# Bidirectional recurrence feeding a SiLU-gated FFN: the gain 1-d² moved into the exponent, two batches' results moved off VectorE

**Profile.** How to read it: one execution, slowest core, us unless ns; L and a number is a source line. 1 busy time by engine, 2 the same in 40 slices (tenths; PEclk the granted TensorE clock), 3 DMA queues, 4 the chain that set the end, 5 groups by cost and what they waited for, 6 DMA issues and landing times.

```text
span 68.0 us, 890 instructions
## 1 busy us (share of the span) xinstructions
PE 45.4 (67%) x284; PEld 39.6 (58%) x284; DVE 57.2 (84%) x90; ACT 51.1 (75%) x85; POOL 16.6 (24%) x21
## 2 busy tenths in 40 slices
PE   0030000009999196999999599999999699998600
PEld 0020000006788195887799488789998499987300
DVE  0029999999898999999999999999999795899900
ACT  3448579999998999976999999499799961944000
POOL 3002000000000004999000699910004200490000
PEclk9999999999999999999999999999999999999999
DMA  0698998999998000000000040000400000000062
GB/s 0 201 179 221 386 406 346 411 298 359 356 366 330 4 10 0 0 0 0 0 5 0 5 164 0 0 0 0 154 0 0 0 0 10 0 0 0 10 228 90
DMA packets 2887, 7.71 MB, mean 113 GB/s; under 512 B 448, under 2 KB 704, under 8 KB 2880
## 3 DMA queue, kind: packets, MB, share of 16 engines
q1 hardware_dynamic: 2592, 7.34, 31.2%
q10 hardware_dynamic: 288, 0.27, 1.2%
HBM read 4.34 MB, written 1.05 MB: 79 GB/s over the span
## 4 chain that ended last, share of the span: by engine, by line
DVE 62%; issue 10%; PE 8%; ACT 7%; DMA 5%; POOL 2%; DVEq 1%
DVE ek L374 13%; DVE fwd L368 12%; DVE hdn L427 9%; DMA chan<-chan_in 5%; PE gu L552 5%; DVE y_hi L409 4%; DVE res L450 4%; PE gu L535 3%; DVE bonus L392 3%; DVE prod L412 3%; DVE h_lo L436 2%; DVE den L389 2%; DVE rest L415 2%; DVE bonus L399 2%; ACT fwd L258 2%
## 5 line engine op out<-in xcount | busy, mean ns | idle before, releaser
L569 PE MATMUL dn<-hdn,wd 128*128 128x256 f32 (+1 forms) x64 | 14.9, 386 | 1.5 <-DVE hdn L427 1.5
L569 PEld LDWEIGHTS dn<-hdn,wd 128*128 128x128 f32 (+1 forms) x64 | 11.7, 189 | 4.0 <-DVE hdn L427 1.0
L552 PE MATMUL gu<-y_hi,wgu_hi 128*128 128x256 f32 x84 | 11.7, 295 | 0.5 <-DVE y_hi L409 0.5
L278 ACT ACTIVATE sg<-gu,gu_scale 128x256 f32<-128x256 f32 (+1 forms) x24 | 9.9, 471 | 2.7 <-PE gu L552 2.7
L552 PEld LDWEIGHTS gu<-y_hi,wgu_hi 128*128 128x128 f32 x84 | 10.8, 197 | 1.8 <-DVE y_hi L409 0.9
L427 DVE SCALAR_TENSOR_TENSOR hdn<-gu,gu_scale,sg 128x256 f32<-128x256 f32 (+1 forms) x24 | 10.5, 475 | 1.1 <-ACT sg L278 1.0
L552 PE MATMUL gu<-y_lo,wgu_hi 128*128 128x256 f32 x88 | 11.1, 282 | 0.0
L535 PE MATMUL gu<-y_hi,wgu 128*128 128x256 f32 x8 | 4.1, 671 | 10.3 <-DVE y_hi L409 10.3
L552 PEld LDWEIGHTS gu<-y_lo,wgu_hi 128*128 128x128 f32 x88 | 10.7, 188 | 0.0
L374 DVE TENSOR_TENSOR_SCAN ek<-dk,fwd 128x1028 f32<-128x1028 f32 (+1 forms) x5 | 9.3, 1865 | 0.3 <-ACT fwd L258 0.3
L368 DVE TENSOR_TENSOR_SCAN fwd<-dk,ek 128x1028 f32<-128x1028 f32 (+1 forms) x5 | 9.4, 1872 | 0.2
(11 more groups left out here) (61 smaller groups left out, 68.9 us busy)
## 6 DMA issues: line engine op xcount, KB each, us to landing
wgu<-wgu_in SPq DMA_DIRECT2D x2, 704.0 KB, 8.7
wgu_hi<-wgu SPq DMA_DIRECT2D x2, 704.0 KB, 4.8
k<-k_in SPq DMA_DIRECT2D x4, 256.0 KB, 5.3
x<-x_in SPq DMA_DIRECT2D x4, 256.0 KB, 6.5
wd<-wd_in SPq DMA_DIRECT2D x1, 768.0 KB, 6.2
wd_hi<-wd SPq DMA_DIRECT2D x1, 768.0 KB, 4.0
out<-res SPq DMA_DIRECT2D x2, 256.0 KB, 2.4
out<-res ACTq DMA_DIRECT2D x1, 256.0 KB, 2.9
```

Source lines behind the costliest of these rows:

```text
L278: nc.scalar.activation(sg[0:rows, j], gu[j][0:rows, 0], ACT.Silu, scale=gu_scale[0:rows, b, j:j + 1]).then_inc(sg_s, 1)
L552: last = nc.tensor.matmul(gu[j][:, s], w_gu[:, c, 2 * j + s], as_read(part[:, b % 2, c]), start=first and s == 0 and c == 0, stop=final an ...
L569: last = nc.tensor.matmul(dn[:, c], wd[0:rows, j, c * P:(c + 1) * P], hdn[0:rows, b % 2, j], start=j == 0 and c == 0, stop=j == NF and c = ...
```

**Timings so far.**

| what | before |
|---|---|
| median of 3 runs | 70.26 us (70.02 to 70.46) |
| the profiled execution: time, span | 69.83 us, 68.0 us |
| granted TensorE clock | full throughout |
| busy: VectorE (DVE), ScalarE (ACT), TensorE (PE), GpSimd (POOL) | 57.2 (84%), 51.1 (75%), 45.4 (67%), 16.6 (24%) us |
| chain of waits, share of the span | VectorE 62%, issue 10%, TensorE 8%, ScalarE 7%, DMA 5%, GpSimd 2% |
| VectorE scans, 128x1028 | 2.3 us each |
| ScalarE's scaling of the forward sums | 8 x 0.72 us |
| ScalarE's table loads | 1.28 us each |
| hidden products on VectorE | 24 in 10.5 us |

**Computes.**

```python
decay = exp(-exp(w))[None, :] * (0.5 + 0.5 * tf)         # per batch and channel
ek = exp(minimum(k, 30.0));  ekv = ek * v
# forward and backward: a = a * decay + ekv_t ; b = b * decay + ek_t  -> nf, df, nb, db
euk = exp(minimum(u + k, 30.0))
num = nf + nb - ekv + euk * v
den = df + db - ek + euk
y = sigmoid(x) * (num / maximum(den, 1e-08)) * (0.8 + 0.2 * tf)
g = (y @ gate_w.T) * gate_s
h = silu(g) * ((y @ up_w.T) * up_s)
out = x + (h @ down_w.T) * down_s
```

**Change tried.** Since the recurrence is linear, the factor 1-d² on the forward sums can be put into what is summed. For batches 1 to 3 ScalarE computes `log_gain = ln(1-d²)` once (8 numbers per partition) and adds it as the bias of the exponential that makes `ek`, now in two halves, as the bias is per block and channel. The backward scan then reads the forward sums as they are. At the turn, the seam between rows, the decay of the last step is replaced by d/sqrt(1-d²) (`edge4`, from `root`), which GpSimd writes at the ends of the rows in `dk`. Batch 0 keeps the scaling. The sum `dn` of batches 0 and 1 is scaled by ScalarE into `down_scaled`, and GpSimd adds `x`; VectorE makes the results of batches 2 and 3 only. The tanh of a batch moves ahead of a table load, and the last stores change queues.

```diff
+            def row_ends(b):
+                nc.gpsimd.tensor_scalar(
+                    dk[:, b, 1:2 * ROW + 1].rearrange("p (c s t) -> p c s t", c=HC, s=2)[:, :, :, T - 1],
+                    edge4[:, :, b:b + 1].broadcast_to([P, HC, 2]), 0.25, 1.0, ALU.mult, ALU.mult).then_inc(ends_s, 1)
+            def result(b):
+                pool.wait_ge(x_in_s[b], 16)
+                pool.wait_ge(dscaled_s, HC * (b + 1))
+                nc.gpsimd.tensor_tensor(res[:, b % 2], down_scaled[:, :, :], x[:, b], ALU.add).then_inc(res_p, 1)
...
+            pool.wait_ge(root_s, 1)
+            nc.gpsimd.tensor_tensor(edge4[:, :, :], root[:, :, :], decay4[:, :, :], ALU.mult).then_inc(edge_s, 1)
+            pool.wait_ge(edge_s, 1)
+            for b in range(1, B):
+                row_ends(b)
...
                 weigh_values(b)
                 bonuses(b)
+                result(b - 2)
...
             def exp_k(b):
                 act.wait_ge(kc_s, HC + b)
-                nc.scalar.activation(ek[:, b, :, 0, 0:T], kc[:, b], ACT.Exp).then_inc(ek_s, 1)
+                for c in range(HC):
+                    nc.scalar.activation(ek[:, b, c, 0, 0:T], kc[:, b, c], ACT.Exp,
+                                         bias=log_gain[:, c, b:b + 1]).then_inc(ek_s, 1)
...
+            def scale_down(b):
+                act.wait_ge(dn_s, b + 1)
+                if b >= 1:
+                    act.wait_ge(res_p, b)
+                for c in range(HC):
+                    nc.scalar.activation(down_scaled[:, c], dn[:, c], ACT.Copy, scale=col(C_DS + c)).then_inc(dscaled_s, 1)
...
             reciprocals(0)
+            nc.scalar.activation(log_gain[:, :, :], gain[:, 1], ACT.Ln, bias=gain_guard[:, 0:1]).then_inc(lgain_s, 1)
+            act.wait_ge(lgain_s, 1)
+            nc.scalar.activation(root[:, :, :], log_gain[:, :, :], ACT.Exp, scale=-0.5).then_inc(root_s, 1)
             exp_k(1)
...
-            scale_forward(1, 0)
-            scale_forward(1, 1)
             weight_lows(wd, wd_s, HC)
             act.preload_act_table_set("silu_and_others")
+            tanhs(1)
             for b in range(1, B):
-                tanhs(b)
                 for j in range(NJ):
                     silu(b - 1, j)
+                if b + 1 < B:
+                    tanhs(b + 1)
                 act.preload_act_table_set("natural_log_exp_and_others")
                 reciprocals(b)
                 if b + 1 < B:
-                    scale_forward(b + 1, 0)
-                    scale_forward(b + 1, 1)
+                    gate(b + 1)
                 if b == 1:
                     exp_k(3)
                     exp_uk(3)
                     decays(3)
+                if b < B - 1:
+                    scale_down(b - 1)
                 act.preload_act_table_set("silu_and_others")
...
             def backward(b, n=0):
                 c0, c1 = scans(b)[n]
-                dve.wait_ge(scaled_s, HC * b + c1)
+                if b == 0:
+                    dve.wait_ge(scaled_s, c1)
+                else:
+                    dve.wait_ge(fwd_s, scans_before(b + 1))
...
-                if b == 2:
-                    result(0)
                 for j in range(ahead, NJ):
                     hidden(b - 1, j)
                 if b + 1 < B:
                     forward(b + 1)
                 quotient_parts(b)
-                if b == 2:
-                    result(1)
...
                     if b >= 1:
-                        pe.wait_ge(res_s, HC * b)
+                        pe.wait_ge(dscaled_s, HC * b)
```

More of the change, by code:

```diff
@@ L23 @@
 LN_GUARD = 1e-30
+GAIN_GUARD = 1e-16
 C_W, C_U = 0, HC
@@ L65, in build @@
         guard = sb("guard", [P, 1])
+        gain_guard = sb("gain_guard", [P, 1])
         tf = sb("tf", [P, 2, B])
@@ L71, in build @@
         gain = sb("gain", [P, 2, HC, B])
+        log_gain = sb("log_gain", [P, HC, B])
+        root = sb("root", [P, HC, B])
+        edge4 = sb("edge4", [P, HC, B])
         gu_scale = sb("gu_scale", [P, B, 2 * NJ])
@@ L96, in build @@
         h_lo = sb("h_lo", [P, len(SPLIT), NF, T], F32R)
+        down_scaled = sb("down_scaled", [P, HC, T])
         res = sb("res", [P, 2, HC, T])
@@ L115, in build @@
         wsum_s, wcross_s, flag_s = sem("wsum_ready"), sem("wcross_ready"), sem("flag_ready")
+        lgain_s, root_s, edge_s, ends_s = (sem("log_gain_ready"), sem("gain_root_ready"), sem("edge_ready"),
+                                           sem("row_ends_ready"))
         kc_s, dk0_s, dk1_s, dk_s = sem("k_clamped"), sem("dk0_ready"), sem("dk0_second_ready"), sem("dk_ready")
@@ L127, in build @@
         dn_s, res_s = sem("down_ready"), sem("res_ready")
+        dscaled_s, res_p = sem("down_scaled"), sem("res_ready_on_gpsimd")
         def scans(b):
@@ L172, in _ @@
             for b in range(B - 2):
-                sp.wait_ge(res_s, HC * (b + 1))
+                sp.wait_ge(res_p, b + 1)
                 sp.dma_start(out[:, b], res[:, b % 2]).then_inc(out_s[b % 2], 16)
-            for c in range(HC):
-                sp.wait_ge(res_s, HC * (B - 1) + c + 1)
-                sp.dma_start(out[:, B - 1, c], res[:, (B - 1) % 2, c]).then_inc(out_last_s, 16)
+            sp.wait_ge(res_s, HC)
+            sp.dma_start(out[:, B - 2], res[:, B % 2]).then_inc(out_s[B % 2], 16)
+            sp.wait_ge(res_s, HC + 1)
+            sp.dma_start(out[:, B - 1, 0], res[:, (B - 1) % 2, 0]).then_inc(out_last_s, 16)
             sp.wait_ge(out_s[0], 16 * (B // 2))
@@ L187, in _ @@
             nc.gpsimd.memset(guard[:, :], LN_GUARD).then_inc(guard_s, 1)
+            nc.gpsimd.memset(gain_guard[:, :], GAIN_GUARD).then_inc(guard_s, 1)
             def weigh_values(b):
-                pool.wait_ge(ek_s, HC + b)
+                pool.wait_ge(ek_s, HC * (b + 1))
                 nc.gpsimd.tensor_tensor(ek[:, b, :, 1, 0:T], ek[:, b, :, 0, 0:T], k[:, b],
                                         ALU.mult).then_inc(ekv_s, 1)
+            def row_ends(b):
+                nc.gpsimd.tensor_scalar(
+                    dk[:, b, 1:2 * ROW + 1].rearrange("p (c s t) -> p c s t", c=HC, s=2)[:, :, :, T - 1],
+                    edge4[:, :, b:b + 1].broadcast_to([P, HC, 2]), 0.25, 1.0, ALU.mult, ALU.mult).then_inc(ends_s, 1)
             def gated(b):
@@ L242, in tanhs, with gate @@
                 nc.scalar.activation(th[:, b], x[:, b], ACT.Tanh, scale=0.5).then_inc(th_s, 1)
-                if b >= 2:
-                    act.wait_ge(th_s, b + 1)
-                    nc.scalar.activation(th[:, b], th[:, b], ACT.Identity, bias=ones[:, 0:1]).then_inc(gate_s, 1)
+            def gate(b):
+                act.wait_ge(th_s, b + 1)
+                nc.scalar.activation(th[:, b], th[:, b], ACT.Identity, bias=ones[:, 0:1]).then_inc(gate_s, 1)
             def decays(b):
                 nc.scalar.activation(
-                    dk[:, b, 1:2 * ROW + 1].rearrange("p (c s t) -> p c s t", c=HC, s=2)[:, :, :, 0:T],
-                    decay4[:, :, b:b + 1].unsqueeze(3).broadcast_to([P, HC, 2, T]), ACT.Copy,
+                    dk[:, b, 1:2 * ROW + 1].rearrange("p (c s t) -> p c s t", c=HC, s=2)[:, :, :, 0:T - 1],
+                    decay4[:, :, b:b + 1].unsqueeze(3).broadcast_to([P, HC, 2, T - 1]), ACT.Copy,
                     scale=0.25).then_inc(dk_s, 1)
@@ L262, in reciprocals @@
                 if b == 0:
-                    act.wait_ge(guard_s, 1)
+                    act.wait_ge(guard_s, 2)
                 act.wait_ge(den_s, b + 1)
@@ L342, in _ @@
                 h_lead(B - 1, j)
-            act.wait_ge(res_s, HC * (B - 1))
-            act.dma_start(out[:, B - 2], res[:, B % 2]).then_inc(out_s[B % 2], 16)
+            act.wait_ge(res_s, 2 * HC)
+            act.dma_start(out[:, B - 1, 1], res[:, (B - 1) % 2, 1]).then_inc(out_last_s, 16)
         @block.vector
@@ L352, in weigh_values @@
             def weigh_values(b):
-                dve.wait_ge(ek_s, HC + b)
+                dve.wait_ge(ek_s, HC * (b + 1))
                 nc.vector.tensor_tensor(ek[:, b, :, 1, 0:T], ek[:, b, :, 0, 0:T], k[:, b],
@@ L366, in forward @@
                     dve.wait_ge(dk_s, b)
+                    dve.wait_ge(ends_s, b)
                 c0, c1 = scans(b)[n]
```

**After the run.** New time over old: 0.9961, so close to no change.

| | before | after |
|---|---|---|
| median, interleaved runs | 70.27 us (69.75 to 70.55, 20 runs) | 69.94 us (69.61 to 70.26, 20 runs) |
| ratio | | 0.9961, 95% interval 0.9943 to 0.9979 |
| profiled execution: time, span | 69.83, 68.0 us | 70.02, 68.2 us |
| busy DVE, ACT, PE, POOL | 57.2, 51.1, 45.4, 16.6 us | 56.7, 50.0, 44.5, 25.7 us |

What follows compares the result with a forecast made beforehand. VectorE and TensorE, both nearly full mid-kernel, were taken as the bound, so both had to get earlier. The terms 0.3 + 0.65 = 0.95 us gave 69.3 us, range 68.8 to 70.1 us.

Steps and rivals of the forecast that it cites:

- The scaling of batches 1 to 3 is gone, 0.3 us.: Backward scan of batch 1 on VectorE: its 0.30 us wait for ScalarE's scaling goes, a gain of 0.3 us.
- The hidden products of batch 1 start about 1.1 us earlier, so TensorE gains 0.3 + 0.65 us.: VectorE without batch 0's result starts these 1.1 us earlier; TensorE's down product gains only 0.3 + 0.65 us.
- The term of 0.65 us: TensorE's down product of batch 1, which waited 0.73 us for hidden products, starts 0.65 us earlier beyond the 0.3.
- ScalarE is in time.: ScalarE loses 1.3 us of scaling per batch, gets about 0.9 of dn scaling; batch 1's SiLUs become paced by TensorE.
- The second result mostly buys slack.: Batch 1's result leaving VectorE, 0.9 us, mostly gives slack, as y_hi of the last batch waits for ScalarE's reciprocal.
- The forecast's way to slower: Before batch 3's forward scan, GpSimd's gating and weighing stretched to twice 1.27 and 1.18 us: 70.8 us; over 1% slower 0.09.
- The swapped last stores are worth 0.1 us at most.: Tail of the kernel: unchanged, with the last stores on swapped queues worth 0.1 us at most.

**Why the prediction was wrong.**

The forecast was 69.3 us, a gain of 0.95 us: 0.3 us from the scaling that went and 0.65 us from `result(0)` leaving VectorE. The kernel took 69.94 us, ratio 0.9961 (0.9943 to 0.9979): 0.33 us. That this lies within the stated 68.8 to 70.1 us is luck, as nothing in the forecast's reckoning led there: one of its two gains was cancelled by a cost that it had put at nothing.

**The main cause.** The new GpSimd add of `result(0)` held VectorE up for as long as its departure had freed it. GpSimd began the add under the backward scan of batch 2, made no progress until the scan ended, and then worked for 1.09 us. During these VectorE's `den`, whose two operands are in SBUF, took 1.60 us instead of 0.69, +0.91 us. What had left VectorE at this place were two evictions, which had put the hidden products 0.79 us later (37.72 to 38.51). With the add cut to one column per block (the other 255 were left out), `den` took 0.69 us, TensorE's wait ahead of the down product of batch 1 fell from 0.90 us to none, and the kernel took 68.84 us, 1.1 us less. With an add of the same size put alone into the kernel before, `den` took 1.35 us and the kernel 70.74 instead of 70.26 us.

**"The scaling of batches 1 to 3 is gone, 0.3 us."** Right, and a little small. The backward scan of batch 1 started at 21.57 instead of 21.98 us. With the logarithm's part alone, and the results back on VectorE, the kernel took 69.83 us against 70.26 before, 0.43 us less (ratio 0.9927, 0.9903 to 0.9951). It is the whole of the measured gain.

**"The hidden products of batch 1 start about 1.1 us earlier, so TensorE gains 0.3 + 0.65 us."** This is the step that failed. It took the evictions off VectorE and let the add on GpSimd run beside VectorE at no cost to it; the cost was 0.91 us. The hidden products started 0.29 us earlier (38.22 instead of 38.51), and TensorE's down product too (38.84 instead of 39.13). The term of 0.65 us was small besides: TensorE's wait there was 0.73 us, and with the add cut to one column all of it went. That kernel was 1.42 us faster than before, where 0.43 for the logarithm's part and 0.73 for the wait make 1.16; the remaining 0.26 us isn't attributed. The trace of the kernel before held the warning:

```profile
27.74 1.92 POOL L201 TENSOR_SCALAR euk<-euk 128x512 f32<-128x512 f32 x1
29.74 2.53 POOL L203 TENSOR_TENSOR bonus<-euk,k 128x512 f32<-128x512 f32 x1
```

```profile
28.90 2.30 DVE L368 TENSOR_TENSOR_SCAN fwd<-dk,ek 128x1028 f32<-128x1028 f32 x1
...
31.96 0.86 DVE L412 SCALAR_TENSOR_TENSOR prod<-den,y_hi 128x512 f32<-128x512 f32 x1
```

A GpSimd product of 128x512 took 1.18 us as `ek`, and 2.53 us as `bonus`, where it was issued under a scan (29.74 to 32.27, while the scan ended at 31.20). `prod`, issued at 31.96, took 0.86 us instead of 0.69. The Trainium skill gives a reason in the page "SBUF — State Buffer", section "SBUF: two separate sides": VectorE and GpSimd share one pair of SBUF ports, and a VectorE operation with two SBUF inputs and a GpSimd operation that reads SBUF hold it one at a time, each for its whole length. Most rows agree: a GpSimd add of two elements per partition, issued under a scan, is recorded as 2.06 us and ends within 0.01 us of the scan's end. One kind of row does not: GpSimd's minimum over `euk`, already running when the scan at 28.90 was issued, ended at 29.66, and the scan took its usual 2.30 us. So that the pair is held for the whole length of every GpSimd operation isn't borne out here; what the runs show is the hold-up by adds and products.

**"ScalarE is in time."** Right. The SiLUs of batch 1 start at 35.86 instead of 37.45 us and wait 0.69 us for TensorE. The forward scan of batch 1, ahead of which the logarithm and the split exponentials were added, started at 18.25 us, where it had started at 18.27.

**"The second result mostly buys slack."** Right in its effect: `y_hi` of batch 3 waits 0.80 us for ScalarE's reciprocal, where it waited 0.31. That add too was issued under a scan and took 3.28 us.

**The forecast's way to slower: GpSimd's gating and weighing stretched, the forward scan of batch 3 late.** The suspect was right, the place wrong. Gating and weighing took 1.27 and 1.18 us as before, and the forward scan of batch 3 started 0.09 us after the hidden products, where it had been 0.03. The harm was done to VectorE itself, not to what GpSimd delivers, and ahead of those two.

**"The swapped last stores are worth 0.1 us at most."** Nothing contradicts it. With the stores put back the kernel took 69.96 us, against 69.94.

**What to carry to other kernels.**

Work given to GpSimd isn't free to VectorE because nobody waits for it: look at what VectorE runs in the same stretch. If a GpSimd add or product is issued under a long VectorE scan, expect it to stand still until that ends and then to hold VectorE's next operation with two SBUF operands, if that comes at once, for most of its own undisturbed length (0.91 us here, for an add that worked 1.09 us). The hidden products, which take one operand from PSUM, were not held: three of them took 1.24 us beside the second GpSimd add, and 1.24 us in the kernel with the results on VectorE, where GpSimd was idle. A stretch of that kind is where such an add would have to lie, which was not tried. In this kernel the hidden products of batch 1 (38.22 to 40.78) already lie beside GpSimd's gating and weighing (38.43 to 40.84), for which the next scan waits, so there is no free place among them.

**What the runs showed of the hardware.**

- A recorded length on GpSimd can be almost all waiting: 128x2 elements, 2.06 us. What is left of an operation issued under a scan is its end less the scan's end, here 1.09 us for an add of 128x512 float32, where a product of that size took 1.18 us with no scan in the way.
- An issue time that differs by tenths decides who is held. In the changed kernel GpSimd's minimum over `euk` is issued 0.05 us after the forward scan of batch 3 and takes 3.96 us; its next product then reaches into the last backward scan, which takes 2.67 instead of 2.29 us. With the results back on VectorE the minimum is issued 0.66 us ahead of the scan, and both take their usual time, 1.92 and 2.30 us. This does not come from the longer `den`: with the add cut to one column the minimum and the backward scan also take 3.96 and 2.67 us. In the changed kernel it did no harm, as `y_hi` of batch 3 then waits 0.80 us for ScalarE. The rows, first of the changed kernel, then with the results back on VectorE:

```profile
40.87 2.30 DVE L414 TENSOR_TENSOR_SCAN fwd<-dk,ek 128x1028 f32<-128x1028 f32 x1
...
40.92 3.96 POOL L226 TENSOR_SCALAR euk<-euk 128x512 f32<-128x512 f32 x1
44.96 1.53 POOL L228 TENSOR_TENSOR bonus<-euk,k 128x512 f32<-128x512 f32 x1
...
45.99 2.67 DVE L423 TENSOR_TENSOR_SCAN ek<-dk,fwd 128x1028 f32<-128x1028 f32 x1
```

```profile
40.16 1.92 POOL L225 TENSOR_SCALAR euk<-euk 128x512 f32<-128x512 f32 x1
...
40.82 2.30 DVE L410 TENSOR_TENSOR_SCAN fwd<-dk,ek 128x1028 f32<-128x1028 f32 x1
```

- Adding a tile to itself held `den` for 0.66 us (one profile), adding two different tiles for 0.91 (two profiles). Why the first is shorter was not examined.
